# Matmuls into unread banks in three waits of TensorE, between the summed messages and the first expert

**Trace summary.** One profiled execution on the slowest core, in us unless ns is written; L12 is line 12 of the kernel. 1 busy time (PEld: TensorE's weight loads), 2 busy tenths in 40 slices (PEclk: granted clock), 3 DMA queues, 4 the chain that ended last, 5 costly groups with the idle time before them and its releaser, 6 DMA issues. The chain is left out here.

```text
span 816.8 us, 14525 instructions
## 1 busy us (share of the span) xinstructions
PE 778.4 (95%) x4537; PEld 673.6 (82%) x4538; DVE 517.2 (63%) x891; ACT 454.9 (56%) x804; POOL 451.6 (55%) x381
## 2 busy tenths in 40 slices
PE   4889999999999999999999989999999995999998
PEld 3678888888888888888888868888888884999998
DVE  3357656566555656656556667778787886756564
ACT  2435455444555544555554477776767674857470
POOL 1577777777777777777777335545445463000000
PEclk9899999999999999999999989999999995999999
DMA  7789899999999999999999966665656543002101
GB/s 208 201 290 352 314 323 327 335 346 335 332 339 328 337 335 339 332 335 326 332 323 346 342 248 225 241 220 207 219 206 241 203 135 103 1 28 103 51 26 33
DMA packets 66431, 201.48 MB, mean 247 GB/s; under 512 B 9826, under 2 KB 17554, under 8 KB 66402
## 3 DMA queue, kind: packets, MB, share of 16 engines
q1 hardware_dynamic: 40266, 118.12, 40.4%
q0 software_dynamic: 25024, 81.94, 30.6%
q10 hardware_dynamic: 1112, 1.06, 0.5%
HBM read 155.93 MB, written 45.14 MB: 246 GB/s over the span
## 5 line engine op out<-in xcount | busy, mean ns | idle before, releaser
L120 POOL DMA_INDIRECT pre<-table_dst,idx x157 | 168.2, 1071 | 49.4 <-issue 47.5
L438 POOL DMA_INDIRECT from_src<-table_src,idx x157 | 164.8, 1050 | 47.8 <-issue 47.8
L359 POOL TENSOR_TENSOR hvT_lo<-hv,hvT_hi 128x1024 fp32r<-128x1024 f32 x40 | 99.2, 2481 | 111.1 <-ACT hvT_hi L354 111.1
L622 PE MATMUL p_h<-eaT_hi,w_hi 128*128 128x512 f32 (+1 forms) x320 | 136.0, 425 | 1.8 <-DVE eaT_lo L531 1.5
L622 PE MATMUL p_h<-eaT_lo,w_hi 128*128 128x512 f32 (+1 forms) x320 | 126.0, 394 | 0.0
L622 PE MATMUL p_h<-eaT_hi,w_lo 128*128 128x512 f32 (+1 forms) x320 | 125.9, 393 | 0.0
L555 DVE TENSOR_TENSOR pre<-pre,from_src 128x512 f32<-128x512 f32 (+1 forms) x157 | 99.8, 695 | 28.6 <-DMA from_src<-table_src,idx 28.5
L574 DVE TENSOR_TENSOR h_lo<-h_full,h_hi 128x512 fp32r<-128x512 f32 (+1 forms) x80 | 54.3, 681 | 97.0 <-ACT h_full L501 96.8
L633 PEld LDWEIGHTS p_h<-ident,pre 128*128 128x128 f32 x628 | 77.6, 140 | 22.7 <-DVE pre L555 1.9
L633 PE MATMUL p_h<-ident,pre 128*128 128x128 f32 x628 | 92.9, 272 | 1.3 <-DVE pre L555 1.1
L500 ACT ACTIVATE h_hi<-p_h 128x512 fp32r<-128x512 f32 (+1 forms) x78 | 45.8, 588 | 82.3 <-PE p_h L633 82.3
(11 more groups left out here) (226 smaller groups left out, 1695.8 us busy)
## 6 DMA issues: line engine op xcount, KB each, us to landing
h_val<-hv_st SPq DMA_DIRECT2D x40, 512.0 KB, 4.7
z_gate<-zg_st SPq DMA_DIRECT2D x40, 512.0 KB, 8.3
hv<-h_val SPq DMA_DIRECT2D x40, 512.0 KB, 4.4
gate<-z_gate SPq DMA_DIRECT2D x40, 512.0 KB, 3.4
ea<-in_edge_attr_dram SPq DMA_DIRECT2D x39, 512.0 KB, 8.0
raw<-in_L_ffn_W_dram SPq DMA_DIRECT2D x16, 512.0 KB, 4.7
pre<-table_dst,idx POOLq DMA_INDIRECT x157, 6.8
from_src<-table_src,idx POOLq DMA_INDIRECT x157, 5.4
```

The lines of the kernel that those rows point to most:

```text
L120: pool.indirect_dma_start(pre[b][0:n, t, :], None, table_dst, bass.IndirectOffsetOnAxis(ap=idx[b][0:n, t:t + 1], axis=0)).then_inc(got_dst ...
L359: nc.gpsimd.tensor_tensor(hvT_hl[b % 2][1][:], hv[b][:], hvT_hl[b % 2][0][:], ALU.subtract).then_inc(hv_lo, 1)
L438: pool.indirect_dma_start(from_src[b][0:n, t, :], None, table_src, bass.IndirectOffsetOnAxis(ap=idx[b][0:n, T + t:T + t + 1], axis=0)).the ...
L622: last = nc.tensor.matmul(p_h1[c][:, 0:w], w1_hl[wp][:, k, c * P:(c + 1) * P], eaT_hl[par][dp][:, k, 0:w], start=n == 0, stop=alone and n ...
```

**Starting point.**

- time, median of 3 runs: 822.05 us (821.67 to 822.65)
- profiled execution, its own time: 818.59 us
- profiled execution, span of the trace: 816.8 us
- TensorE matmuls, busy: 778.4 us (95%)
- VectorE / ScalarE / GpSimd, busy: 517.2 / 454.9 / 451.6 us
- granted TensorE clock, mean of the span: 0.977 of full speed

**Reference program.**

```python
x = layernorm(x)                               # kept beside the plain x
h = concat(x[dst], x[src], edge_attr)
gate = sigmoid(bn(silu(h @ W1f + b1f) @ W2f + b2f))
msg  = gate * (silu(h @ W1m + b1m) @ W2m + b2m)
agg  = segment_sum(msg, dst)                   # the summed messages, 625 x 256
x1   = x_plain + relu(x + bn(agg))             # bn: mean and variance over the nodes
xn   = layernorm(x1)
combine = softmax of the two largest of xn @ Wg + bg + bias, 0 for the other experts
out  = x1 + sum_e combine[:, e] * (relu(xn @ W1[e] + b1[e]) @ W2[e] + b2[e])
```

**Patch.** Three batches of 14, 14 and 4 matmuls are added on TensorE. Each multiplies a 128x128 block of the first expert's weights (their high part) with 256 columns of the same weights, and writes into a bank whose earlier contents have been read by then and whose new contents nobody reads. The first batch stands behind the transpose of the expert biases, the second behind the transposes back, and the third behind the transposes of the first three normalized tiles. Nothing else is changed.

```diff
+                    def keep_busy(bank, n):
+
+                        pe.wait_ge(w1e_hi, 1)
+                        for _ in range(n):
+                            nc.tensor.matmul(bank[:, 0:F], w1e[0][0][:, 0, 0:P], w1e[0][0][:, 1, 0:F],
+                                             start=True, stop=True)
+
                     pe.wait_ge(n_in, 16 * 5)
                     nc.tensor.transpose(p_b1T, b1_sb[:], ident[0:NE * KH, 0:NE * KH]).then_inc(b1_psum, 1)
+                    keep_busy(p_a, 14)
                     for t in range(NT):
                         pe.wait_ge(yT_ok, KF * (1 + (t >= ND) + (t >= 4)))
...
                             last.then_inc(xnT_psum, 1)
 
+                    keep_busy(p_h[0], 14)
                     transpose_nodes(0, ND)
+                    keep_busy(p_h[3], 4)
```

**Estimate beforehand.** It took a chain of small steps over four engines, TensorE's at half clock, as the bound. Savings of 1.8 us and twice about 0.35 us, less 0.1 to 0.3, net about 2.2 us: 820.0 us, range 819.3 to 822.1.

**After the run.** The edit saved 0.7% of the run time.

| | before | changed |
|---|---|---|
| time, median | 822.05 us (819.60 to 822.65, 5 runs) | 815.36 us (814.82 to 817.55, 5 runs) |
| ratio to before | | 0.993 (95% interval 0.9908 to 0.9951) |
| profiled execution, time / span | 818.59 / 816.8 us | 815.36 / 813.5 us |
| granted clock, mean of the span | 0.977 | 0.990 |
| the same kernel in two later sets, medians | 820.8 and 820.1 us (35 and 31 runs) | 818.4 and 817.5 us (12 runs each) |

What follows compares the result with a forecast made beforehand.

Steps and rivals of the forecast that it cites:

- Where the clock stood: First expert's product: clock 0.50 until about 696.0 us, then 1.00; first 24 matmuls 5.43 us, next 24 3.61 us.
- The price of an added matmul: In TensorE's waits: about 0.12 us each at full clock, 0.22 to 0.24 at half; 14 take 3.0 to 3.4 us at most.
- the forecast's slow case: Clock never rises, batches overrun their waits by 0.1 to 0.2 us each, time 822.4 us; chance of slower 0.05.
- Unbroken work raises the clock before the transposes back: First batch plus the transposes ahead give over 5 us of unbroken work, so full clock is expected before the transposes back.
- the forecast's own rival: Batches end early at full clock, leaving gaps over 1 us where it may fall again; only 0.7 to 1.5 us gained.
- The sum of the stretch: First product and two transpose steps on the chain save 2.5 us; less VectorE's cost, net about 2.2 us.
- 0.35 at each of two transpose steps: About 0.35 us saved at each of the two transpose steps that hold up the other engines.
- 0.1 to 0.3 for VectorE: Last two normalized tiles move up only 0.7 us while TensorE wants them 2.5 us earlier; costs 0.1 to 0.3 us.
- Behind it TensorE is busy to the end, so the gain stays: After the stretch TensorE was said to be busy to the end, so the net gain of about 2.2 us stays.

**Why the prediction's sum was right and its time wrong.**

The main cause of the outcome, as far as it repeats: the added matmuls bring TensorE's clock from 0.50 to 1.00 before the first expert's product. That shortens the stretch between the transposes of the summed messages and the second half of that product from 20.67 to 18.61 us in the two profiles. In two later sets of 12 runs the kernel was faster by 2.0 and 1.8 us (ratios 0.9976 and 0.9978). The 6.7 us of the first five runs (815.36 beside 822.05 us) are that and about 4.7 us more, which did not repeat and whose cause is open in the main.

**Where the clock stood (right).** The forecast said that the first expert's 24 matmuls take 5.43 us because the clock is at half, and 3.6 us at full. With the change they took 3.74 us. With the same batches on 8 of 128 rows TensorE was as busy in its waits, the clock stayed at 0.50, and the time was that of before (1.0003). The clock is the mechanism.

**The price of an added matmul (right).** Forecast 0.12 us at full clock and 0.22 to 0.24 at half; measured 17 in 2.13 us (0.125) and 14 in 3.29 us (0.235). At full clock they fit the waits. At half clock 14 just fill the first wait (3.29 us) and outlast the second (2.97 us): on 8 rows, at half clock throughout, the first product began 0.4 us later than before, about the overrun of 0.1 to 0.2 us a batch that the forecast's slow case has.

**Unbroken work raises the clock before the transposes back (right in most executions).** In the first profile the rise came at 682.3 us, inside the first batch. In two of the six profiles with these three batches and nothing added ahead of them the whole first batch ran at half clock, the clock rose late and fell again as the first product began, and the stretch took 19.90 and 19.65 us. That is about the forecast's own rival, by which the clock may fall again in the gaps of over 1 us that the batches leave, for a gain of only 0.7 to 1.5 us; that the gaps bring the fall was not tested. The two parts of the change do not count alike: with the first batch alone the clock fell again in the next wait (stretch 20.26 us, as in the kernel before repeated, 20.27), while with the later two alone the stretch took 19.12 us, three quarters of the gain.

**The sum of the stretch (net right, terms partly off).** Forecast: 1.8 us in the product and 0.35 at each of two transpose steps, less 0.1 to 0.3 for VectorE, net 2.2 us. The 0.35 does not follow from the figures given for it (0.79 us at half clock and 0.21 at full differ by 0.58). Measured: 0.31 us (0.81 to 0.50) and 0.24 us (0.69 to 0.45) at the transposes, 0.37 us in VectorE's steps right behind them, which the forecast did not have, and 1.7 us in the product (5.43 to 3.74). Behind the product 0.55 us are lost: 0.21 us of waiting for VectorE, and the rest in the two transpose steps that follow it (0.43 + 0.33 us instead of 0.21 + 0.21). Net 2.06 us, so the terms' errors nearly cancel. Over all profiles of the two kernels up to this point, the means are (20.67 + 20.27 + 20.51 + 21.59 + 21.30) / 5 = 20.9 us before and (18.61 + 18.60 + 18.62 + 18.60 + 19.90 + 19.65) / 6 = 19.0 us changed: 1.9 us, which agrees with the 2.0 and 1.8 us of the later sets.

**"Behind it TensorE is busy to the end, so the gain stays", and the range of 819.3 to 822.1 us (wrong).** This is the step that failed, in two ways.

- Busy is not full clock. In the profile before, the clock fell a second time, behind the ten expert-bias matmuls on 8 rows ahead of the last product. That product took 8.81 us, while the same 60 matmuls took 7.1 to 7.2 elsewhere. The row was in the chain and was not read. In the changed kernel's profile it took 7.28 us: 1.5 us that the sum did not have. The fall was there in 6 of 8 profiles without the whole change and in none of 6 with it, all with these products in one piece. Whether the change takes it away, by moving those products 2 us forward, or whether this is chance, stays open: with matmuls added to move them back, it did not return in two runs, and in the kernel before with matmuls added it was there in one run of two.
- The forecast put at nothing what scatters ahead of the change. The first pass over the edges ended between 477.5 and 483.1 us in the profiles, and 35 runs of the kernel before in one set went from 818.1 to 824.8 us. The forecast took its sum from a profiled execution of 818.59 us and set it off from a median of 822.05 without asking what lies in the 3.5 us between them. A range of 2.8 us, narrower than that scatter, could miss the median of a few runs even with the right saving: the later ratios, taken from 822.05 us, give 820.1 and 820.2 us, inside the range, while the later medians themselves, 818.4 and 817.5 us, lie below it.

What share each has in the first result can be shown only in part. Beside the two later sets, the first one's median is lower by 3.0 and 2.1 us for the changed kernel and higher by 1.3 and 1.9 us for the kernel before. On the changed side, its profile and that of the second set, spans of 813.5 and 816.2 us, differ by 2.7 us, all of it present at the end of the first pass. Also, all five first runs had a mean granted clock of 0.985 or more, while nine of the 24 later ones had 0.981 or less and took 3 us more on the mean (820.0 beside 817.1 us). On the side of before, the five runs have no trace, so how their part divides between the first pass and the second fall is not shown. Scatter alone is not a full answer: three of the five first runs (814.82 to 815.36 us) are quicker than every one of the 24 later ones (from 815.40). Each later set ran on another chip, and on which chip the first ran is not on record, so that rival stands untested.

**What to carry to other kernels.**

Matmuls on unread data in TensorE's waits paid here where the next real work was long enough to use the full clock. It is the wait right ahead of that work that has to be filled: filling only the earlier of two waits gained nothing measurable, filling only the later one gave three quarters of the gain. Look for low clock behind short stretches of thin matmuls too, even where the engine is 100% busy, and compare equal groups along the chain: one of 8.81 us among neighbours of 7.1 shows it at once. When the expected gain is 0.3% and runs of one kernel scatter by 0.8%, read the gain from the stretch in several profiles and take the whole time only from many runs, in more than one set.

**What the runs showed of the hardware that I had not expected.**

- Matmuls over 8 of 128 rows kept TensorE busy, and the clock stayed at 0.50 under three batches of them; the same batches on 128 rows raised it, and in four of six profiles it was at 1.00 through the first product.
- Going back and forth between the bias products (8 rows, plain float32) and the expert products cost time with TensorE busy throughout: ten matmuls in one piece and 60 behind them took 2.34 + 7.28 us, in five pieces about 5 x (0.62 + 1.61) = 11.15 us, at a granted clock of 1.00.
- With all the waits filled from the last messages on, the ten transposes of the sums began at full clock (eight in 1.04 us instead of 1.90), and the stretch took 17.9 us.
